# The order of the routing groups on four engines, and the send order of first and second experts

### What does this kernel compute?

```python
x = x + memory_layer(group_norm(x))                 # 32 sequential steps of a learned memory
t = tokens(x)
t = t + window_attention(layer_norm(t))             # 32 keys around each token
t = t + experts(layer_norm(t))

def experts(x, Wr, br, ln_g, ln_b, W1, b1, W2, b2): # 4096 tokens, D=128, E=8, H=512
    probs = softmax(x @ Wr + br)
    top_p, top_idx = top_k(probs, 2)
    weights = top_p / top_p.sum(-1)
    xn = (x - mean(x)) * rsqrt(var(x) + 1e-5)
    xe = xn * ln_g[e] + ln_b[e]
    h = gelu(xe @ W1[e] + b1[e])
    y = h @ W2[e] + b2[e]
    return sum over the two chosen e of weights * y
```

### What was edited?

`rows` and `features` change places on ScalarE, and so do `second` and `odds`. On GpSimd all first-expert transfers of a group go ahead of its second-expert transfers, each half with waits of its own. On TensorE the first half of `router` waits for four normalised tiles where it waited for eight, and `counts` stands ahead of `values(2g+3)`. On VectorE `masked(2g+4)` and `remainder(g)` stand inside `routed`, after the counts are handed over.

```diff
@@ -1280,12 +1280,12 @@
                     if 2 * g + 2 < NTB:
                         turned_weights(2 * g + 2)
                     roots(g)
+                    features(g)
                     rows(g)
-                    features(g)
                     if 2 * g + 3 < NTB:
                         turned_weights(2 * g + 3)
+                    odds(g)
                     second(g)
-                    odds(g)
                 act.wait_ge(owner_ready, 4)
                 for j in range(NJ):
                     if j >= 2:
@@ -1307,12 +1307,14 @@
                 nc.gpsimd.tensor_copy(identb[:, :], sb["cst"][:, C_ID:C_ID + 128]).then_inc(id_ready, 1)
                 pool.wait_ge(sb["filled"], 32)
                 for g in range(GR):
-                    pool.wait_ge(place_ready, 2 * g + 2)
-                    pool.wait_ge(meta_ready, 2 + 2 * g + 2)
-                    pool.wait_ge(x_lo, g + 1)
-                    pool.wait_ge(x_dup, g + 1)
-                    for i in range(GT):
-                        for k in range(2):
+                    for k in range(2):
+                        pool.wait_ge(place_ready, 2 * g + k + 1)
+                        pool.wait_ge(meta_ready, 2 + 2 * g + k + 1)
+                        if k == 0:
+                            pool.wait_ge(x_lo, g + 1)
+                        else:
+                            pool.wait_ge(x_dup, g + 1)
+                        for i in range(GT):
                             nc.gpsimd.indirect_dma_start(sb["xg"][:, :], bass.IndirectOffsetOnAxis(ap=place[:, g, k, i:i + 1], axis=0),
                                                          row[k][:, tile_of(g, i), :], None).then_inc(sent, 16)
                 for j in range(NJ):
@@ -1345,10 +1347,10 @@
                     m.then_inc(v_done, 1)
 
                 def router(g):
-                    pe.wait_ge(xn_ready, GT * (g + 1))
                     if g == 0:
                         pe.wait_ge(load, 32)
                     for j in range(2):
+                        pe.wait_ge(xn_ready, GT * g + B * j + B)
                         pe.wait_ge(xnf_ready, 2 * g + j)
                         for b in range(B):
                             m = nc.tensor.transpose(ps_xn[:, 128 * b:128 * b + 128], xn[g % 2][:, B * j + b, :], ident)
@@ -1377,8 +1379,9 @@
                     router(g)
                     if 2 * g + 3 < NTB:
                         weights(2 * g + 3)
+                    counts(g)
+                    if 2 * g + 3 < NTB:
                         values(2 * g + 3)
-                    counts(g)
 
                 def turn(j):
 
@@ -1530,6 +1533,9 @@
                     link(nc.vector.tensor_reduce(mk[:, :], key[:, :, :], AX.X, ALU.max))
                     link(nc.vector.tensor_tensor(two[:, :, :], key[:, :, :], per_tile(mk[:, :]), ALU.is_ge))
                     nc.vector.tensor_tensor(both[:, :, :].rearrange("p e n -> p n e"), one[:, :, :], two[:, :, :], ALU.add).then_inc(count_ready, 1)
+                    if 2 * g + 4 < NTB:
+                        masked(2 * g + 4)
+                    remainder(g)
                     dve.wait_ge(ex_ready, g + 1)
                     link(nc.vector.tensor_scalar(p1[:, :], p2[:, :], 1.0, None, ALU.add))
                     link(nc.vector.reciprocal(p1[:, :], p1[:, :]))
@@ -1563,10 +1569,7 @@
                     normed(g)
                     if 2 * g + 2 < NTB:
                         valued(2 * g + 2)
-                    remainder(g)
                     routed(g)
-                    if 2 * g + 4 < NTB:
-                        masked(2 * g + 4)
                     if 2 * g + 3 < NTB:
                         valued(2 * g + 3)
```

### What does the profiler show before the change?

The page is one execution under the profiler, slowest core; times in us unless marked ns, Lnnn a source line. Parts: engine busy times, 40 slices in busy tenths (PEclk is TensorE's granted clock), DMA queues, the critical chain, the costliest instruction groups (busy, mean ns, idle before and its releaser), DMA issues. The chain is left out here.

```text
span 1043.2 us, 24156 instructions
## 1 busy us (share of the span) xinstructions
PE 771.2 (74%) x7837; PEld 480.4 (46%) x7837; DVE 725.6 (70%) x1815; ACT 642.5 (62%) x1446; POOL 581.1 (56%) x742
## 2 busy tenths in 40 slices
PE   2556888888888888888888859945557630999970
PEld 2335444444444544544445423421146520888860
DVE  0583588888888888888888861487766760677756
ACT  2453688878888888888888822128623420888850
POOL 0041577777677677677677649410004775476660
PEclk9785799999999999999999989988755555999995
DMA  9001999994000000000000023012000111233317
GB/s 219 0 1 36 190 181 178 98 6 2 0 0 0 0 0 0 0 0 0 0 0 0 0 70 95 0 42 59 1 1 25 51 49 57 67 90 87 86 59 242
DMA packets 107692, 51.97 MB, mean 50 GB/s; under 512 B 42480, under 2 KB 100488, under 8 KB 107648
## 3 DMA queue, kind: packets, MB, share of 16 engines
q1 hardware_dynamic: 101408, 41.31, 26.7%
q0 software_dynamic: 4544, 9.38, 2.7%
q10 hardware_dynamic: 1696, 0.72, 0.4%
HBM read 19.40 MB, written 29.44 MB: 47 GB/s over the span
## 5 line engine op out<-in xcount | busy, mean ns | idle before, releaser
L511 DVE SCALAR_TENSOR_TENSOR l_m<-l_m,l_eta,lp_g 128x256 f32<-128x256 f32 x512 | 219.4, 475 | 37.8 <-PE lp_g L623 26.0
L360 POOL TENSOR_TENSOR s_w<-l_kw,l_m 128x512 f32<-128x512 f32 x192 | 238.4, 1280 | 11.7 <-DVE l_m L511 11.7
L457 ACT ACTIVATE l_kw<-s_w,l_keep_lr 128x256 f32<-128x256 f32 x384 | 171.3, 506 | 0.0
L1321 POOL DMA_INDIRECT f_yg<-f_yr,f_xmeta x78 | 83.1, 1065 | 53.5 <-DVE f_yr L1616 41.3
L1316 POOL DMA_INDIRECT f_xg<-f_xrow,f_place x64 | 62.5, 977 | 54.9 <-DVE f_place L1547 36.3
L1607 DVE TENSOR_TENSOR f_hs_lo<-f_hh,f_hs_hi 128x512 bf16<-128x512 f32 x78 | 50.4, 688 | 36.2 <-PE fp_y L1433 29.6
L450 ACT COPY l_wt<-lp_b 128x512 f32<-128x512 f32 x96 | 56.5, 588 | 27.7 <-PE lp_b L616 27.7
L1296 ACT ACTIVATE f_hh<-fp_v,f_bcol 128x256 f32<-128x256 f32 x156 | 61.3, 476 | 19.3 <-PE fp_v L1415 19.0
L365 POOL TENSOR_TENSOR l_kw<-s_w,l_keep 128x512 f32<-128x512 f32 x64 | 65.2, 1040 | 0.1
L616 PE MATMUL lp_b<-s_cst,s_w 128*128 128x128 f32 x384 | 62.2, 285 | 2.2 <-ACT s_w L498 1.3
L616 PEld LDWEIGHTS lp_b<-s_cst,s_w 128*128 128x128 f32 x384 | 43.4, 142 | 32.2 <-ACT l_wt L450 13.7
(11 more groups left out here) (311 smaller groups left out, 1965.4 us busy)
## 6 DMA issues: line engine op xcount, KB each, us to landing
f_xg<-s_pad SPq DMA_DIRECT2D x1, 17280.0 KB, 107.1
f_xt<-f_xg SPq DMA_DIRECT2D x39, 130.0 KB, 2.2
r_w<-in_L_ffn_W_dram SPq DMA_DIRECT2D x16, 256.0 KB, 4.1
s_w<-f_yg SPq DMA_DIRECT2D x16, 256.0 KB, 3.7
xs<-in_x_dram SPq DMA_DIRECT2D x4, 512.0 KB, 9.5
out_dram<-s_x SPq DMA_DIRECT2D x8, 256.0 KB, 2.9
s_xsh<-t_xl SPq DMA_DIRECT2D x4, 448.0 KB, 3.5
f_yg<-f_yr,f_xmeta POOLq DMA_INDIRECT x78
```

The costliest lines, as they stand in the source:

```text
L360: nc.gpsimd.tensor_tensor(W[k][:, half(h), :], KW[k][:, half(h), :], M[k][:, half(h), :], ALU.add).then_inc(w_ready[k], 1)
L457: m = nc.scalar.mul(KW[k][:, b, :], W[k][:, b, :], keep_lr[:, b:b + 1])
L511: i = nc.vector.scalar_tensor_tensor(out=M[k][:, b, :], in0=M[k][:, b, :], scalar=eta[:, b:b + 1], in1=ps_g[b][:, 0:256], op0=ALU.mult, op ...
L1321: nc.gpsimd.indirect_dma_start(sb["yg"][:, :], bass.IndirectOffsetOnAxis(ap=xmeta[:, j, a, 0:1].bitcast(mybir.dt.int32), axis=0), yr[j % R ...
```

### How fast was the old version?

| what | value |
|---|---|
| time, median of 3 runs | 1046.48 us (1044.91 to 1047.65) |
| the profiled execution: its own time | 1045.01 us |
| its span in the profile | 1043.2 us |
| busy TensorE, VectorE, ScalarE, GpSimd | 74%, 70%, 62%, 56% of the span |
| transfers of L1316 (64), mean of one | 977 ns |
| first and second `place` of group 0 (L1547) written from | 792.80 us, 793.56 us |
| first and second `place` of group 1 (L1547) written from | 815.21 us, 816.01 us |
| last transfer of L1316 lands | about 880.4 us |
| first product of the expert jobs (L1415) | 885.94 us |

### What happened to the run time?

Change in run time: -0.41%.

| | before | after |
|---|---|---|
| time, median (7 runs each) | 1046.11 us | 1042.18 us (1040.62 to 1043.78) |
| ratio after to before, 95% interval | | 0.9959 [0.9950, 0.9969] |
| the profiled execution: its own time | 1045.01 us | 1042.03 us |
| its span | 1043.2 us | 1040.2 us |
| first normalised tile of group 0 starts | 776.74 us | 777.26 us |

The change took 3.9 us off the median (the ratio says 4.3 us, with 3.2 to 5.2 us as its interval). In the two profiled executions it is 3.0 us, and all of it lies ahead of the last indirect transfer: from there to the end the two spans agree within 0.01 us.

The account below looks back on a forecast made before the run. GpSimd's row of 64 indirect transfers was taken to bound the stretch; 1.2 us from an earlier first transfer and 2.5 us from its two waits make 3.7 us, giving 1042.8 us, range 1040.4 to 1045.6 us.

Parts of the forecast that it names:

- The first transfer starts 1.2 us sooner: Start of group 0: `place` written sooner and logits earlier, less 0.6 us given back, start the first indirect transfer 1.2 us earlier.
- The router, which starts after four of a group's eight normalised tiles: TensorE, ahead of the first transfer: starting after four tiles where eight take 2.14 us brings the logits about 1.0 us earlier.
- The masks and the remainder: VectorE ahead of `place`: about 1.0 and 1.19 us of work where it idled 1.50 us, about 0.6 us given back.
- the first half of the transfers no longer waits for the second place: GpSimd at group 0: the first half waits only for the first `place`, written 0.76 us ahead of the second, saving 0.8 us.
- VectorE's period falls from 22.4 to about 20.8 us: VectorE from group to group: loses the masks and 1.0 us before the logits, gains 0.6 us; sixteen transfers take 20.2 us.
- The waits, 2.7 us, go but for 0.2 us: GpSimd between groups: its two idles for VectorE, 2.7 us above the usual gap, shrink by 2.5 us, with 0.2 us left.
- The sum, 3.7 us: Whole kernel: 1.2 us from the earlier first transfer plus 2.5 us from the waits, with the expert jobs behind unchanged.
- the masks' move on VectorE: VectorE's period: the masks, about 1.0 us with their tail, no longer stand after `place`, which shortens the period.

### Why was the prediction right?

The prediction said 1042.8 us, a gain of 3.7 us; measured were 1042.18 us, 3.9 us by the medians and 4.3 us by the ratio 0.9959 (0.9950 to 0.9969). The main cause is the one it named: GpSimd's 64 indirect transfers bound the routing, about 1.26 us apart, and the change starts them sooner and takes away the two waits between them (0.72 and 1.98 us above the usual gap of 0.30 us). The last one started at 875.12 us where it had started at 878.13 us, and the rest of the kernel took 165.08 and 165.07 us.

Step by step:

- **The first transfer starts 1.2 us sooner.** Counted from group 0's first normalised tile it started 16.67 us on, where it had been 17.95 us: 1.28 us. The terms came close too. The router, which starts after four of a group's eight normalised tiles, was to save 1.0 us: the logits came 7.40 us after that tile's start in place of 8.36 us, 0.96 us sooner. The masks and the remainder (the low halves of the rows), which now stand ahead of the slot numbers, cost 0.45 us more than the idle time they fill; 0.6 us was forecast, where its own rows make 0.7 us (1.0 and 1.19 us against 1.50 us of idle time). And the first half of the transfers no longer waits for the second place, which is written 0.77 us behind the first (0.8 forecast). In absolute time only 0.76 us show, as that tile itself started 0.52 us later, in code that the change does not touch.
- **VectorE's period falls from 22.4 to about 20.8 us.** The first places of groups 0, 1 and 2 were ready at 792.97, 813.63 and 833.32 us: 20.66 and 19.69 us apart, against the 20.2 us of sixteen transfers. The forecast's own terms make 21.0 us and not 20.8 us (22.4, less 1.0 for the masks and 1.0 for the logits, plus 0.6). What they left out is a wait of 0.33 us for ScalarE's square root ahead of the normalisation of group 1, which went as well: from the first place of group 0 to that normalisation it was 6.30 us and is 5.02 us, 1.28 us less where the masks alone were to save 1.0 us. Group 2 has no masks ahead of its place, hence its 19.69 us.
- **The waits, 2.7 us, go but for 0.2 us.** They went altogether, 2.70 us. But 0.45 us came back in the transfers themselves: the stretch from the first to the last shrank by 2.25 us (83.44 to 81.19 us), and one transfer takes 984 ns on average where it took 977 ns. This is the step that failed in its reason: 0.2 us were left for GpSimd waiting a little, and what was lost was no wait but longer transfers, 0.45 us. The long ones are those that start inside VectorE's remainder. After the change two of them took 1.24 and 1.61 us in place of 0.96 us, 0.93 us more, with no wait behind them to swallow it. Before, two took 1.43 and 1.31 us, 0.82 us more, but a wait for VectorE followed each. So these make 0.11 us of the 0.45 us; the rest lies in small differences, such as several transfers of 1.00 to 1.07 us, and was not looked into.
- **The sum, 3.7 us.** 1.28 us and 2.25 us make 3.53 us, which is what the last transfer gained from the first normalised tile on (101.39 to 97.86 us), 0.2 us under the forecast.

What the prediction did not see is that the change is more than its result needs. It counted the masks' move on VectorE as a term of the shorter period. With only the router's earlier start (TensorE's wait for four tiles, and ScalarE's copy of the turned tiles ahead of the rows) and the send order, and masks, remainder, exponential and counts left where they had been, the kernel took 1040.94 us against 1045.95 us (ratio 0.9952, 0.9939 to 0.9965): no slower than with all of it. In its profile one place came about 2.1 us early while TensorE's clock was high for some microseconds; without that the last transfer would be an estimated 0.4 us later, and still no later than with the whole change. The router's earlier start alone took 1043.51 us, a ratio of 0.9970; all but that took 1043.72 us, a ratio of 0.9978. In the profiles they bring the last transfer 2.73 and 1.98 us forward, and the whole change 3.53 us, so these halves do not add to the whole. They take away the same waits: one removes 1.98 us and the other 2.03 us of the 2.70 us that there are. Once no wait is left, a further cut of VectorE's period buys nothing; only what comes ahead of the first transfer still counts. With 2.5 us of extra work on VectorE in the first group the last transfer came 2.34 us later; with the same work in the last group it came no later, though that group's places were written 2.54 us later.

The send order alone made no difference that could be measured (ratio 1.0001): it started the transfers 0.77 us sooner, and one transfer of 1.83 us that met a remainder, behind the last wait, took that back. Whether the counts' move on TensorE does anything by itself, and what the whole change gives without the send order, was not tried.

### What carries over to other kernels?

Where one engine must issue a fixed row of transfers and another feeds it, compare the feeder's period with the row's length first (here 22.4 against 20.2 us a group): cuts of the period pay only until the waits are gone, and beyond that only what lies ahead of the first transfer does. Parts of a reordering that shorten the same period are not worth the sum of their single gains (2.73 and 1.98 us alone, 3.53 us together), so a smaller edit may do as well. A gain of 0.8 us can vanish in one collision of 0.9 us, so look at the long ones in a row of equal instructions before a small gain is believed or doubted.

### What did the runs show of the hardware?

An indirect transfer of GpSimd that starts inside VectorE's remainder (1.19 to 1.25 us, 128x1024) is held back. In all eight kernels it ended 0.82 to 0.85 us after the remainder's end, except where it started less than 0.1 us before that end and took its usual 0.96 us; it never took under 0.95 us. Three examples, as start of the transfer, end of the remainder and end of the transfer: 810.71, 811.11 and 811.95 us after the change; 830.03, 830.81 and 831.64 us there; and with the send order alone 846.43, 847.42 and 848.26 us. A transfer that had started ahead of the remainder took 1.08 us at most. The remainder is an instruction with both inputs in SBUF. The Trainium skill, page "SBUF — State Buffer", section "Who interferes with whom", says: "A DVE instruction with two SBUF inputs contends with a GpSimd instruction that reads SBUF" (DVE is VectorE), and that the order of issue decides who is blocked. The traces agree with that rule where the remainder starts first. Where the transfer started first they show no blocking of VectorE: the remainder after the change kept its 1.22 us and began without a gap behind the masks, with a transfer running since 809.33 us. No run here changed where the remainder's inputs lie, so that these are the cause was not tried.

TensorE's granted clock can rise for some microseconds in the routing, and in one kernel a place then came about 2 us sooner. In these two answers for 797 to 806 us and 818 to 827 us (columns: stretch, its length, busy us and instructions of each engine, granted clock, share of the DMA engines, GB/s), the first is the kernel with the router's earlier start alone and the second that with the router's earlier start and the send order:

```profile
797.00:806.00 9.00, 8.08 (x42) 7.08 (x41) 6.53 (x25) 2.55 (x5) 6.87 (x8) 0.50 0.14 45
818.00:827.00 9.00, 8.08 (x43) 7.19 (x42) 6.66 (x26) 3.06 (x5) 6.87 (x8) 0.50 0.16 53
```

```profile
797.00:806.00 9.00, 8.02 (x40) 7.13 (x41) 7.05 (x27) 3.61 (x5) 6.87 (x8) 0.50 0.16 53
818.00:827.00 9.00, 7.20 (x45) 6.04 (x45) 7.62 (x34) 4.41 (x8) 6.86 (x8) 0.69 0.16 53
```

A mean of 0.50 is the lower level, 1.2 GHz; 0.69 means that part of the stretch ran at 2.4 GHz. The sixteen products of the logits took 1.90 us there in place of 3.42 us, and the logits of group 2 came 20.4 us after those of group 1, where those of group 1 came 21.4 us after those of group 0. ScalarE takes in TensorE's next products and copies the rows before it makes the exponential, and VectorE's wait for that fell from 1.56 to 0.47 us. Together the first place came 19.30 us after the one before it, in place of 21.44 us. A short rise stands in group 0 of the kernel after too (eight attention products in 1.16 us where it has 2.02 to 2.08 us elsewhere), ahead of the first normalised tile. What brings it on was not looked into.
